# Attention and a top-2 mixture of experts on one core: where the last tiles are routed, who splits the last matrix, when the gates are computed, and products of ones at the start

## The chip, the cores and the metric

The kernel runs on one core of one Trainium2 chip. The metric is the device time of one execution in microseconds (us); of several runs the median is given. TensorE (PE) multiplies, VectorE (DVE) and ScalarE (ACT) work on SBUF and PSUM, GpSimd (POOL) works on SBUF and issues the DMAs with indices (scatter and gather), SyncE (SP) issues most of the other DMAs. Each engine runs its own instructions in the order in which the program writes them, and waits on semaphores.

## The reference

There are 1354 rows of 256 numbers. An attention layer whose scores get twice the matrix `adj` added is followed by a layer of 8 experts, of which each row uses two:

```python
x = x + softmax(q @ k.T * scale + adj + adj) @ v        # q, k, v from layernorm(x)
xf = layernorm(x)
scores = xf @ router_w + router_b
topk_p, topk_i = top_k(softmax(scores), 2)
h = xf @ w1[e] + b1[e]                                   # 256 -> 512, for the two experts e of a row
gated = silu(h @ wg[e] + bg[e]) * (h @ wv[e] + bv[e])    # 512 -> 512
y = gated @ w2[e] + b2[e]                                # 512 -> 256
x = x + sum over the two e of topk_p[e] * y
```

## The kernel before

**Precision.** Every factor of a product is split into a high part (a rounded copy, mostly by ScalarE) and the rest (a subtraction, `sub`, by VectorE or GpSimd), and three products are summed. Names end in `_hi` and `_lo` for the two.

**Start.** x, Wv, Wk, Wq and the biases are loaded. TensorE turns Wv and the bias rows, waits for Wq, and multiplies Wq with Wk (line 1018). Rows are normalised, turned, and become values and queries.

**The tile stage.** The rows are 11 tiles of 128 (`TILES = 11`). Step s of `tiles(s)` (s = 1 to 11, on TensorE, VectorE and ScalarE) handles the softmax and the mix of tile s-1 and the routing of tiles s-2 to s-4. In the same steps the experts' matrices are prepared: since h is linear in x, `w1[e] @ wg[e]` and `w1[e] @ wv[e]` are multiplied beforehand. There are 16 such matrices (`MATS = 16`), number j with two halves, `multiply(j, 0)` and `multiply(j, 1)`, each of four chunks of three products of 512 columns (line 997). For a matrix ScalarE makes the high part (`matrix_hi`), GpSimd the rest in four chunks (`chunk_lo`, line 592), VectorE the bias sums (`gather_bias`, line 1418, four instructions) and `keep_product` copies a result out.

**Routing of a tile t.** `normalise2(t)` (VectorE), `turn_xn2(t)` and `route(t)` (TensorE, lines 1213 and 1159), `choose(t)` (VectorE, the two experts), `rank(t)` (TensorE, lines 1182 and 1183: the place of each row in its expert's region; it needs `count_tile(t-1)` of GpSimd, line 609), `place_tile(t)` (VectorE, positions `posi`) and `scatter(t)` (GpSimd, two DMAs with indices, line 617, that write the rows to `expert_rows`). `count_tile(t)` needs `rank(t)`.

**After the last step** (from 230 us) there is a piece written out by hand: matrices 13, 14 and 15 (`LATE = 13`), mixed with the routing of tiles 8, 9 and 10. When all 22 scatters have landed, SP loads the first block of rows (`xblk`, line 518), TensorE turns it (`turn_rows(0)`, line 1282), ScalarE and VectorE split it (`bT_hi`, `bT_lo`).

**Tables.** VectorE computes, in small instructions that each wait for the one before (`table(...)`), the number of blocks of each expert, the row and expert of each block (`block_row`, `step_experts`), the softmax of the scores, positions for the end (`ypos_i`), then `row_count`, `needs` (how many blocks must be out before a tile's results can be fetched, lines 1719 to 1725) and the gates (`gate_weights`, lines 1729 to 1734). Then it increments `tables_done`, for which SP and GpSimd wait.

**Blocks.** The sorted rows are 29 blocks of 128 (`BLOCKS = 29`). Step s of `experts(s)` multiplies block s (line 1306), adds biases (VectorE, lines 1754 and 1762), turns the gated result of block s-1 and multiplies block s-2 with w2. VectorE's last instruction of step s is the `ysum` of block s-2 (line 1780), which ScalarE stores to `expert_out`. Meanwhile GpSimd splits the weights of the coming experts (`product_lo`, `down_lo`).

**End.** After the last expert's weights GpSimd runs a loop over k = 0, 1 and the 11 tiles: a gather DMA of the tile's results (line 723), which reads `needs` and waits until so many blocks are out; in between `add_first(t)` (lines 707 and 710) multiplies with the gate and adds, three tiles behind the gathers of k = 0. VectorE adds the second part (`add_second`, line 1743) behind its last `ysum`, and SP stores the output.

## Time and profile before

| | us |
|---|---|
| median of 3 runs | 422.5 (420.83 to 422.7) |
| the profiled execution, time | 422.16 |
| the same, span of the profile | 420.4 |
| start until the first scores | 0 to 50 |
| tile stage, 16.06 us a step in its middle | 50 to 230 |
| last matrices and last routing | 230 to 262 |
| blocks, 4.87 us each in their middle | 262 to 410 |
| last gathers and store | to 420.4 |

Lines of the profile have this form: start, duration, engine, line of the kernel, operation, output<-input, and in brackets how long the engine had been idle before and what released it. "issue" is time in which it waited for nothing that the profile shows; on GpSimd ahead of a gather it covers the reading of `needs`. An engine name with a q (POOLq, DVEq) is its sequencer: register loads and the issue of DMAs. [...]

### The profile page before, as it was taken

Reading aid. Unit: us, or ns where it says so; the run is one execution under the profiler, and the core shown is the slowest. Engines: PE = TensorE matmul, PEld = TensorE weight load, DVE = VectorE, ACT = ScalarE, POOL = GpSimd, SP = SyncE. Lnnn points to the kernel's source line nnn. Section 1 sums busy time; section 2 is a strip of 40 time slices with the busy share of each in tenths; the row PEclk is TensorE's granted clock in tenths of the full one; section 3 lists DMA queues with packets and bytes.
Section 4 is the critical chain, followed back from the end, with each engine's and each line's share of the span. In section 5 each row is a group of like instructions: output and inputs, shape, how many; then the busy total and the mean of one; then the engine's idle time right before and its main releaser. Section 6 shows DMA issues by size and latency. Waiting matters only on the chain.

```text
span 420.4 us, 8132 instructions
## 1 busy us (share of the span) xinstructions
PE 383.6 (91%) x2273; PEld 331.5 (79%) x2273; DVE 310.5 (74%) x737; ACT 178.5 (42%) x312; POOL 277.3 (66%) x303
## 2 busy tenths in 40 slices
PE   1899989999999999999999696799899999999980
PEld 1788869879889889899788475688788888888870
DVE  4686887977779889698896994577576766676754
ACT  1375584463653553554453362453233223333310
POOL 3743949977386596596597650896986740577771
PEclk9899999999999999999999998899999999999996
DMA  6871569878879789688769956547764722233245
GB/s 209 304 276 51 170 222 326 268 202 269 263 222 301 242 245 322 219 258 268 216 215 339 372 171 209 209 140 245 276 248 150 274 87 74 88 92 90 69 128 177
DMA packets 54485, 89.43 MB, mean 213 GB/s; under 512 B 4658, under 2 KB 34810, under 8 KB 53420
## 3 DMA queue, kind: packets, MB, share of 16 engines
q1 hardware_dynamic: 43044, 75.33, 53.6%
q10 hardware_dynamic: 8776, 8.03, 5.9%
q0 software_dynamic: 2624, 5.56, 4.5%
q8 instruction: 21, 0.34, 0.3%
q14 instruction: 20, 0.16, 0.1%
HBM read 56.13 MB, written 32.77 MB: 211 GB/s over the span
## 4 chain that ended last, share of the span: by engine, by line
PE 64%; DVE 12%; DMA 9%; issue 7%; POOL 4%; POOLq 1%; ACT 1%; DVEq 1%; ACTq 0%
PE ps L997 25%; PE ps L1306 19%; PE ps L1201 6%; DMA xblk<-expert_rows 3%; DVE acc L1418 3%; PE ps L1203 3%; PE ps L1149 2%; PE ps L1340 2%; DMA expert_out<-ysum 2%; PE ps L1282 1%; DMA picked<-expert_out,ypos_i 1%; PE ps L1051 1%; DMA expert_rows<-xn_all,posi_all 1%; POOL picked L723 1%; POOLq L720 1%
## 5 line engine op out<-in xcount | busy, mean ns | idle before, releaser
L592 POOL TENSOR_TENSOR lo<-raw,hi 128x512 fp32r<-128x512 f32 x62 | 80.9, 1333 | 53.1 <-DVE acc L1418 48.7
L1306 PE MATMUL ps<-weights,bT_hi 128*128 x232 | 73.2, 397 | 0.0
L997 PE MATMUL ps<-hi,w1T_lo 128*128 128x512 f32 x128 | 53.1, 414 | 1.1 <-DVE w1T_lo L1359 1.0
L1306 PE MATMUL ps<-weights,bT_lo 128*128 x116 | 49.2, 425 | 2.1 <-DVE bT_lo L1359 2.1
L997 PE MATMUL ps<-hi,w1T_hi 128*128 128x512 f32 x128 | 50.7, 396 | 0.0
L1306 PEld LDWEIGHTS ps<-weights,bT_hi 128*128 128x128 f32 x232 | 44.5, 192 | 7.8
L997 PE MATMUL ps<-lo,w1T_hi 128*128 128x512 f32 x128 | 50.4, 394 | 0.0
L1201 PE MATMUL ps<-v,pT_hi 128*128 128x256 f32 (+3 forms) x242 | 44.8, 286 | 0.7 <-DVE pT_lo L1359 0.7
L1754 DVE TENSOR_TENSOR ps<-ps,bias 128x512 f32<-128x512 f32 x29 | 20.3, 699 | 32.6 <-PE ps L1306 25.2
L1418 DVE SCALAR_TENSOR_TENSOR acc<-raw,b1T,acc 128x512 f32<-128x512 f32 x48 | 42.0, 874 | 1.4
L1306 PE MATMUL ps<-weights,gT_hi 128*128 x232 | 42.7, 282 | 0.0
L723 POOL DMA_INDIRECT picked<-expert_out,ypos_i x22 | 22.7, 1031 | 28.2 <-DMA expert_out<-ysum 20.7
L731 ACT ACTIVATE bT_hi<-ps 128x256 fp32r<-128x256 f32 x29 | 11.2, 385 | 70.4 <-PE ps L1282 70.4
L1201 PEld LDWEIGHTS ps<-v,pT_hi 128*128 128x128 f32 (+3 forms) x242 | 36.9, 186 | 0.9 <-DVE pT_lo L1359 0.9
L731 ACT ACTIVATE ring<-ps 128x512 f32<-128x512 f32 x28 | 16.7, 595 | 48.0 <-PE ps L997 46.5
L1306 PE MATMUL ps<-weights,gT_lo 128*128 x116 | 35.2, 304 | 1.5 <-DVE ysum L1780 1.5
L1306 PEld LDWEIGHTS ps<-weights,gT_hi 128*128 128x128 f32 x232 | 36.0, 190 | 0.0
L681 POOL TENSOR_TENSOR weights<-landed,weights 128x2048 fp32r<-128x2048 f32 x7 | 32.2, 4605 | 3.3 <-ACT weights L731 2.9
L1203 PE MATMUL ps<-v,pT_lo 128*128 128x256 f32 (+3 forms) x121 | 34.1, 282 | 0.0
L617 POOL DMA_INDIRECT expert_rows<-xn_all,posi_all x22 | 24.9, 1132 | 8.9 <-issue 4.8
L731 ACT ACTIVATE hi<-raw 128x2048 fp32r<-128x2048 f32 x16 | 30.4, 1899 | 0.0
L1359 DVE TENSOR_TENSOR pT_lo<-ps,pT_hi 128x512 fp32r<-128x512 f32 (+5 forms) x44 | 20.3, 502 | 12.5 <-ACT pT_hi L731 12.5
(226 smaller groups left out, 969.2 us busy)
## 6 DMA issues: line engine op xcount, KB each, us to landing
expert_rows<-zeros SPq DMA_DIRECT2D x11, 1024.0 KB, 10.4
raw<-in_L_ffn_wg SPq DMA_DIRECT2D x8, 1024.0 KB, 6.5
raw<-in_L_ffn_wv SPq DMA_DIRECT2D x8, 1024.0 KB, 7.4
products<-ring SPq DMA_DIRECT2D x28, 256.0 KB, 5.6
landed<-products SPq DMA_DIRECT2D x7, 1024.0 KB, 7.6
adj_sb<-in_adj SPq DMA_DIRECT2D x10, 677.0 KB
bias<-biases SPq DMA_DIRECT2D x8, 640.0 KB, 5.2
w1raw<-in_L_ffn_w SPq DMA_DIRECT2D x8, 512.0 KB, 5.3
```

The costliest lines, as they stand in the source:

```text
L592: G.tensor_tensor(lo[j % RAWS][:, k, :], raw[j % RAWS][:, k, :], r32(hi[j % HIS][:, k, :]), ALU.subtract).then_inc(m_lo, 1)
L617: pool.indirect_dma_start(out=xs, out_offset=bass.IndirectOffsetOnAxis(ap=posi_all[:n, t, k:k + 1], axis=0), in_=xn2_all[:n, t, :], in_off ...
L681: G.tensor_tensor(weights[:, e % SLOTS, AT_LO:AT_LO + C_SIZE], landed[:, e % SLOTS, AT_LO:AT_LO + C_SIZE], r32(weights[:, e % SLOTS, AT_HI ...
L723: pool.indirect_dma_start(out=picked[:n, t, k, :], out_offset=None, in_=ys, in_offset=bass.IndirectOffsetOnAxis(ap=ypos_i[:n, t, k:k + 1], ...
L731: return nc.scalar.activation(o, i, ACT.Copy)
L997: last = nc.tensor.matmul(o, a, b, start=begins and n == 0, stop=ends and n == len(m) - 1)
L1201: nc.tensor.matmul(ps[:n, MIX, 0:D], pT[0][:w, k, :n], v[:w, k, i, :], start=k == 0 and i == 1, stop=False)
L1203: last = nc.tensor.matmul(ps[:n, MIX, 0:D], pT[1][:w, k, :n], v[:w, k, 0, :], start=False, stop=k == TILES - 1)
L1306: last = nc.tensor.matmul(o, stationary[i][:, k, :], part(e, ats[j] + k * width, width), start=n == 0, stop=n == len(m) - 1)
L1359: return V.tensor_tensor(o, a, b, ALU.subtract)
L1418: V.scalar_tensor_tensor(acc[j % ACCS][:, :], buf[:, k, :], b1T[:, e * KH + k:e * KH + k + 1], first_row[:, :] if k == 0 else acc[j % ACCS ...
L1754: V.tensor_tensor(ps[:, BANK_G[s % 2], :], ps[:, BANK_G[s % 2], :], bias_part(e_gu, 0), ALU.add).then_inc(g_sum, 1)
```

## The change

1. Within step 11 TensorE routes tile 9 in the middle of `multiply(12, 1)`; before, it did so behind the step. The hand-written piece behind it turns and routes tile 10 earlier and ranks 9 and 10 at other places among the products; ScalarE's order there follows (`w1_hi` and `xn2T_part` ahead of `matrix_hi(15)`).
2. GpSimd counts tile 8 ahead of the scatter of tile 7, and no longer splits two chunks of matrix 15. VectorE splits all four, and does this and matrix 15's bias sums behind all routing.
3. TensorE multiplies three of four chunks of `multiply(15, 1)` ahead of `turn_rows(0)`.
4. VectorE waits for the first block's high part, and makes the rest of it, ahead of the gate maximum and the tables behind it. `tables_done` is incremented a first time behind `row_count`. `needs` and the gates are computed behind step 20 of the blocks, and `tables_done` is incremented a second time there. SP and GpSimd's weights wait for the first, GpSimd's loop of gathers for the second.
5. ScalarE's exponentials of the gates move behind `keep_product(31)`.
6. At the start TensorE multiplies 24 times ones by ones (128 by 128, into a bank that nothing reads from then), ahead of its wait for Wq.

```diff
+    WARM = 24
...
+                    if s == TILES:
+                        count_tile(TILES - 3)
                     scatter(s - 4)
-            count_tile(TILES - 3)
-
-            pool.wait_ge(m_hi, MATS)
-            pool.wait_ge(acc_done, KH * (MATS - 1) + 2)
-            for k in range(2):
-                chunk_lo(MATS - 1, k)
+
+            count_tile(TILES - 2)
             scatter(TILES - 3)
-            count_tile(TILES - 2)
             scatter(TILES - 2)
             scatter(TILES - 1)
...
+            pool.wait_ge(tables_done, 2)
 
             for k in range(TOPK):
                 for t in range(TILES):
...
+            for _ in range(WARM):
+                nc.tensor.matmul(ps[:, 0, 0:P], ones_r[:, :], ones_r[:, :], start=True, stop=True)
             pe.wait_ge(wqk_in, 32)
...
-                multiply(j, 1)
+                    multiply(j, 1, range(KH // 2))
+                    route(TILES - 2)
+                    multiply(j, 1, range(KH // 2, KH))
...
             rank(TILES - 3)
-            route(TILES - 2)
+            multiply(LATE, 0, range(1))
             turn_xn2(TILES - 1)
-            multiply(LATE, 0, range(KH // 2))
+            multiply(LATE, 0, range(1, KH - 1))
             route(TILES - 1)
-            multiply(LATE, 0, range(KH // 2, KH))
+            multiply(LATE, 0, range(KH - 1, KH))
             rank(TILES - 2)
-            multiply(LATE, 1, range(KH - 1))
+            multiply(LATE, 1)
             rank(TILES - 1)
-            multiply(LATE, 1, range(KH - 1, KH))
...
-            turn_rows(0)
-            pe.wait_ge(prod_done, 2 * LATE + 2)
-            multiply(LATE + 2, 1)
+            pe.wait_ge(prod_done, 2 * LATE + 2)
+            multiply(LATE + 2, 1, range(KH - 1))
+            turn_rows(0)
+            multiply(LATE + 2, 1, range(KH - 1, KH))
...
-            gather_bias(MATS - 1, range(KH // 2))
             choose(TILES - 2)
             place_tile(TILES - 3)
             w1_rest(LATE // 2 + 1, LATE % 2, COMB)
-            gather_bias(MATS - 1, (2,))
             choose(TILES - 1)
...
             place_tile(TILES - 2)
-            gather_bias(MATS - 1, (3,))
             place_tile(TILES - 1)
-            dve.wait_ge(m_lo, KH * (MATS - 1) + 2)
-            last_rest((2, 3))
+            gather_bias(MATS - 1)
+            dve.wait_ge(m_hi, MATS)
+            dve.wait_ge(m_lo, KH * (MATS - 1))
+            last_rest(range(KH))
...
             for s in range(BLOCKS + 2):
                 experts(s)
+                if s == BLOCKS - 9:
+
+                    gather_needs()
+                    gate_weights()
+                    dve.sem_inc(tables_done)
```

**TensorE, from the end of step 11.** `xn_all` turned is `turn_xn2`, the product with `rw` is `route`, those with `chosen` and `counted` are `rank`. Before:

```order
L1051 MATMUL ps<-ident,w1raw 128x128 x4
L1182 MATMUL ps<-chosen,tri 128x8
L1183 MATMUL ps<-counted,ones 128x8
L1159 MATMUL ps<-rw,xn2T 128x8 x2
L1213 MATMUL ps<-ident,xn_all 128x74 x2
L997 MATMUL ps<-hi_117,w1T_lo 128x512
```

Now:

```order
L1161 MATMUL ps<-rw,xn2T 128x8 x2
...
L1053 MATMUL ps<-ident,w1raw 128x128 x4
L1184 MATMUL ps<-chosen,tri 128x8
L1185 MATMUL ps<-counted,ones 128x8
L996 MATMUL ps<-hi_117,w1T_lo 128x512
L996 MATMUL ps<-lo_116,w1T_hi 128x512
L996 MATMUL ps<-hi_117,w1T_hi 128x512
L1215 MATMUL ps<-ident,xn_all 128x74 x2
```

The routing product of tile 9 stood directly ahead of the turning of tile 10; it now stands six products ahead of step 11's end, and three products of matrix 13 stand ahead of the turning.

**GpSimd, from the counting of tile 7.** `lo` is a split chunk of matrix 15, `expert_rows` a scatter. Before:

```order
L609 TENSOR_TENSOR counted<-counted,chosen 128x8
L617 DMA expert_rows<-xn_all,posi_all 12288x256 x2
L609 TENSOR_TENSOR counted<-counted,chosen 128x8
L592 TENSOR_TENSOR lo_124<-raw_123,hi_125 128x512 x2
L617 DMA expert_rows<-xn_all,posi_all 12288x256 x2
L609 TENSOR_TENSOR counted<-counted,chosen 128x8
L617 DMA expert_rows<-xn_all,posi_all 12288x256 x4
```

Now:

```order
L610 TENSOR_TENSOR counted<-counted,chosen 128x8 x2
L618 DMA expert_rows<-xn_all,posi_all 12288x256 x2
L610 TENSOR_TENSOR counted<-counted,chosen 128x8
L618 DMA expert_rows<-xn_all,posi_all 12288x256 x6
```

The two chunks are gone and all counting stands ahead of the last six scatters.

**VectorE, behind the first block's rest.** `beyond` and the gates stood between `row_count` (`rs<-passed`) and the first load of a block's expert. Before:

```order
L1359 TENSOR_TENSOR bT_lo<-ps,bT_hi 128x256
L1716 TENSOR_TENSOR passed<-tiles_to,ps 128x121 x2
L1718 TENSOR_REDUCE rs<-passed 128x22
L1719 TENSOR_TENSOR passed<-rs,thresholds 128x242
L1723 TENSOR_REDUCE rs<-passed 128x22
L1725 TENSOR_SCALAR needs<-rs,count 128x11 x2
L1729 TENSOR_REDUCE gate_s<-gate_e 128x11
```

They now stand behind the 21st step of the blocks (s = 20):

```order
L1772 TENSOR_TENSOR gated<-ps,silu 128x512
L1364 TENSOR_TENSOR gT_lo<-ps,gT_hi 128x512
L1784 ISA
L1784 TENSOR_TENSOR ysum<-ps,bias 128x256
L1726 TENSOR_TENSOR passed<-rs,thresholds 128x242
L1730 TENSOR_REDUCE rs<-passed 128x22
L1732 TENSOR_SCALAR needs<-rs,count 128x11 x2
L1736 TENSOR_REDUCE gate_s<-gate_e 128x11
```

Eleven instructions of tables moved from ahead of step 0 to behind step 20.

## Rows read from the trace of the kernel before

**Rows 1.** The page's head: the span of the profiled execution.
```profile
span 420.4 us, 8132 instructions
```
**Rows 2.** Timeline of POOL at the end (start, duration, idle before and its releaser).
```profile
362.27 0.95 POOL L723 DMA_INDIRECT picked<-expert_out,ypos_i  x1 [3.34 <-DMA expert_out<-ysum]
363.27 0.94 POOL L707 TENSOR_SCALAR picked<-picked,gates 128x256 f32<-128x256 f32 x1
364.30 0.73 POOL L710 TENSOR_TENSOR x<-x,picked 128x256 f32<-128x256 f32 x1
365.65 1.02 POOL L723 DMA_INDIRECT picked<-expert_out,ypos_i  x1 [0.61 <-issue]
...
410.78 1.42 POOL L723 DMA_INDIRECT picked<-expert_out,ypos_i  x1 [0.30 <-issue]
```
**Rows 3.** The 22 gathers of line 723: time from issue to landing.
```profile
DMA to landing us min/median/max: 2.7/2.9/5.6
```
**Rows 4.** Timeline of DVE: the tables, and the end of step 20 of the blocks.
```profile
245.58 0.24 DVE L1674 TENSOR_TENSOR over<-ps,thresholds 128x88 f32<-128x88 f32 x1
...
250.30 0.25 DVE L1694 TENSOR_REDUCE gate_s<-scores_all 128x11 f32<-128x88 f32 x1
...
252.09 0.18 DVE L1705 TENSOR_TENSOR ypos_i<-rs,pos_all 128x22 int32<-128x22 f32 x1
...
257.43 0.59 DVE L1716 TENSOR_TENSOR passed<-tiles_to,ps 128x121 f32<-128x121 f32 x2
...
258.49 0.41 DVE L1719 TENSOR_TENSOR passed<-rs,thresholds 128x242 f32<-128x242 f32 x1
...
261.59 0.24 DVE L1734 TENSOR_REDUCE gates<-gate_h 128x11 f32<-128x88 f32 x1
...
366.17 0.42 DVE L1780 TENSOR_TENSOR ysum<-ps,bias 128x256 f32<-128x256 f32 x1
```
**Rows 5.** The chain of waits from 205 to 300 us (start, duration, what).
```profile
248.46 5.32 DMA expert_rows<-xn_all,posi_all
253.80 2.04 DMA xblk<-expert_rows
```
**Rows 6.** Timeline of PE from 230 to 266 us, at its idle gaps.
```profile
233.47 0.32 PE L1213 MATMUL ps<-ident,xn_all 74*128 74x74 f32 x2 [1.31 <-issue]
...
238.29 0.17 PE L1182 MATMUL ps<-chosen,tri 128*128 128x8 bf16 x1 [1.22 <-DVE place_in L1536]
...
242.37 0.17 PE L1180 MATMUL ps<-late_hot,ones 128*128 128x22 bf16 x1 [1.64 <-POOL counted L609]
...
255.88 0.69 PE L1282 MATMUL ps<-ident,xblk 128*128 128x128 f32 x2 [3.27 <-DMA xblk<-expert_rows]
...
265.69 0.63 PE L1306 MATMUL ps<-weights,bT_lo 128*128 x1 [2.15 <-DVE bT_lo L1359]
```
**Rows 7.** Timeline of POOL and of DVE around the last scatters.
```profile
235.09 2.51 POOL L592 TENSOR_TENSOR lo<-raw,hi 128x512 fp32r<-128x512 f32 x2
...
244.55 1.95 POOL L617 DMA_INDIRECT expert_rows<-xn_all,posi_all  x1 [0.30 <-issue]
...
234.45 3.32 DVE L1523 TENSOR_SCALAR hot_all<-iota,pair 128x8 f32<-128x8 f32 x2
...
239.17 0.74 DVE L1418 SCALAR_TENSOR_TENSOR acc<-raw,b1T,acc 128x512 f32<-128x512 f32 x1
...
243.77 1.28 DVE L1359 TENSOR_TENSOR lo<-raw,hi 128x512 fp32r<-128x512 f32 x2
```
**Rows 8.** The 22 scatters of line 617: duration min/median/max in ns.
```profile
L617 POOL DMA_INDIRECT expert_rows<-xn_all,posi_all x22: 960/1068/1952, 120.8 to 248.5; - x22
```
**Rows 9.** The start: PE's timeline; DVE's; and a stretch (PE, PEld, DVE, ACT, POOL busy, PEclk, DMA, GB/s).
```profile
9.97 3.65 PE L1018 MATMUL ps<-wk_raw,wq_raw 128*128 128x258 f32 x8 [3.03 <-DMA wq_raw<-in_L_gnn_Wq]
...
14.95 0.15 DVE L1446 COPY bk_turned<-ps 128x4 f32<-128x4 f32 x1
...
16.80:20.00 3.20, 3.20 (x15) 2.90 (x16) 1.91 (x8) 1.16 (x3) 2.25 (x11) 0.50 0.99 337
```

More of the change, by code:

```diff
@@ L959, in _ @@
             keep_product(2 * MATS - 1)
+            act.wait_ge(gate_in, 1)
+            nc.scalar.activation(gate_e[:, :, :], gate_e[:, :, :], ACT.Exp).then_inc(gate_exp, 1)
             act.wait_ge(ys_cleared, 16 * CLEARS)
@@ L1692, in _ @@
             dve.wait_ge(experts_set, 2)
+            dve.wait_ge(bT_hi, 1)
+            sub(bT[0][1][:, :, :], ps[:, BANK_B, 0:D].rearrange("p (k n) -> p k n", n=P), r32(bT[0][0][:, :, :])
+                ).then_inc(bT_lo, 1)
             table(V.tensor_reduce(gate_s[:, 0, :], scores_all[:, :, :], AX_X, ALU.max))
@@ L1718, in _, with gather_needs @@
             table(V.tensor_reduce(row_count, until[:, :, :, :], AX_X, ALU.add))
-            table(V.tensor_tensor(beyond[:, :, :],
-                                  row_count.rearrange("p k (t a) -> p (k t) a", a=1)
-                                  .broadcast_to([P, TOPK * TILES, TILES]),
-                                  thresholds[:, 0:1, :].broadcast_to([P, TOPK * TILES, TILES]), ALU.is_gt))
-            table(V.tensor_reduce(block_count.rearrange("p k t -> p (k t)"), beyond[:, :, :], AX_X, ALU.add))
-            for k in range(TOPK):
-                table(V.tensor_scalar(needs[:, k, :], block_count[:, k, :], upto[:, E - 3 + k:E - 2 + k], None, ALU.add))
+            dve.sem_inc(tables_done)
+            def gather_needs():
+                table(V.tensor_tensor(beyond[:, :, :],
+                                      row_count.rearrange("p k (t a) -> p (k t) a", a=1)
+                                      .broadcast_to([P, TOPK * TILES, TILES]),
+                                      thresholds[:, 0:1, :].broadcast_to([P, TOPK * TILES, TILES]), ALU.is_gt))
+                table(V.tensor_reduce(block_count.rearrange("p k t -> p (k t)"), beyond[:, :, :], AX_X, ALU.add))
+                for k in range(TOPK):
+                    table(V.tensor_scalar(needs[:, k, :], block_count[:, k, :], upto[:, E - 3 + k:E - 2 + k], None, ALU.add))
             def gate_weights():
@@ L1734, in gate_weights @@
                     table(V.tensor_reduce(gates[:, k, :], gate_h[:, :, :], AX_X, ALU.add))
-            gate_weights()
-            dve.sem_inc(tables_done)
             def add_second(t):
@@ L1783, in _ @@
                 experts(s)
+                if s == BLOCKS - 9:
+                    gather_needs()
+                    gate_weights()
+                    dve.sem_inc(tables_done)
             for t in range(TILES):
```

16 lines of the change are left out of this document (6 added, 10 removed).

## The prediction, made before the changed kernel was run

> **What bounds the kernel now.** I read the page first, for the span of 420.4 us [rows 1]; the profiled execution took 422.16, so 1.76 us lie around the span, and the median of the runs shown is 422.5, 0.34 above it. Then I read the chain of waits backwards, and each engine's timeline where the chain changes engine. Three places matter.
>
> The end belongs to GpSimd. Its gather of tile 2 at 362.27 is the last that waits for a block to be stored (3.34 us of idle time). From there it never waits for anybody in earnest: a gather (1.02), two vector instructions of `add_first` (0.94 and 0.73) and 0.61 of reading `needs` repeat in 3.4 us a tile, then eight gathers follow in 1.25 us each, up to the last one at 410.78 [rows 2]. That is a chain of 48.5 us on GpSimd alone. The last gather lands 5.6 us after its issue, where the median is 2.9 [rows 3]; one addition and a store end the kernel.
>
> Between 230 and 266 us routing sets the time. TensorE has idle gaps of 1.31, 1.22 and 1.64 us in the routing, 3.27 ahead of the first block's rows and 2.15 ahead of the second block [rows 6]. The last scatter is issued at 248.46 and takes 5.32 to land, then the first rows take 2.04 [rows 5]. Behind these VectorE still has tables to do, until 261.83 [rows 4], before it touches block 0.
>
> At the start TensorE idles 3.03 us ahead of Wq [rows 9].
>
> **The change part by part.** I write X for how much earlier the blocks run.
>
> *Routing and the last matrix.* The three gaps on TensorE are 4.2 us together [rows 6]. The first is gone if tile 9 is routed within step 11: its choice follows VectorE's normalisation at once, not behind two bias sums. The second came from VectorE, whose `hot_all` took 3.32 us for what are two small instructions, just while GpSimd split its two chunks (2.51 us from 235.09) [rows 7]; those chunks are gone from GpSimd. The third was the count of tile 9 behind the scatter of tile 8; it now stands ahead. So the last positions come some 4 us sooner. GpSimd then has six scatters in a row. An undisturbed one costs 1.07 and 0.30 between two [rows 7, 8]: 1.4 each, and by the order of waits the first can be issued at about 236.6 (tile 9's rank, at 238.29, moves to 235.8 when the first two gaps go, and the count follows), so the last at 236.6 + 5 x 1.4 = 243.6, 4.9 earlier than now. But VectorE does the whole last matrix just then: four bias sums of 0.74 and four subtractions of 0.64 (half of 1.28) [rows 7], 5.5 us in which both engines read SBUF. The one scatter that ran beside two such subtractions took 1.95 [rows 7, 8]. Four scatters so disturbed cost 4 x 0.9 = 3.6 more, and the gain would be 1.3. I take 3.8, nearer to the first, since half of the 22 scatters took 1.07 or less although VectorE worked beside most of them [rows 8]; bounds 1.3 and 4.9. VectorE's own work stays covered: 4 x 0.74 + 4 x 0.64 behind the last position near 240 ends by 246, and its tables begin at 245.58 now [rows 4], so they begin about where they did and end ahead of the first rows as before. TensorE would reach `multiply(15, 0)` 4.2 us sooner than before, at an estimated 245, when its first chunks are split.
>
> [...]
>
> *Three chunks ahead of the first rows.* Nine products of 0.23 us fill 2.1 of the 3.27 idle us before the rows [rows 6]. That alone gives nothing at block 1, which waited for VectorE.
>
> *Tables.* Behind `bT_lo` of block 0 VectorE had 1.06 us of tables up to 258.49 and 3.34 more up to 261.83. Now the 2.0 us from `gate_s` to `ypos_i` (250.30 to 252.27) stand behind it, the 1.06 stay, and the 3.34 go [rows 4]: 1.3 us gained for block 1 and all behind it. The exponentials have VectorE's tables to hide behind.
>
> *Start.* The ones begin at 6.9 us (9.97 - 3.03). The cold products' spacing is bounded by the row of line 1018: 3.65 us for eight records of more than twice the columns, so 0.1 to 0.23 us each and 2.6 to 5.5 us for 24; the upper end would be 2.5 us past Wq. But the product of Wq and Wk is read by VectorE at 14.95 and not sooner, since VectorE is busy until then [rows 9], so 1.3 us of this are hidden. What may be gained is clock. [...] I take +0.2, bounds -1.2 and +1.6.
>
> [...]
>
> So X = 3.8 + 1.3 + 0.2 = 5.3 us, bounds about 2.5 and 8.5 (the upper if the last scatter also lands sooner than in 5.32, since fewer stores compete).
>
> *Needs and gates behind step 20.* This is where I see the cost. `needs` is read ahead of every gather. VectorE's step 20 ends at 366.17 + 0.42 = 366.59 [rows 4]; in the changed kernel at 366.59 - X. The eleven moved instructions take 3.34 us there as before: `tables_done` gets its second increment at 369.93 - X. Then GpSimd reads `needs` (0.61) and issues tile 0, and two spacings of 1.3 later tile 2, at 373.1 - X. Before, that gather was at 362.27. The chain of 48.5 us behind it has no slack, so the last gather is later by 10.9 - X = 5.6 us. Blocks 21 and 22 get VectorE's work up to 3.3 us late; that may cost TensorE as much, but GpSimd, whose chain ends later, nothing as long as the blocks stay ahead of its gathers.
>
> *Tail.* Behind the last gather a part comes back. VectorE has then been free for some us, adds each tile as it lands, and the first large store is out before the last gather is issued, so that may land like the others: 5.6 - 2.9 = 2.7 at most [rows 3], 0 at least, I take 1.2.
>
> Sum: 420.4 + 5.6 - 1.2 = 424.8 of span, and 426.6 with the 1.76 around it. Against the median that is 4.1 us or 1.0% more.
>
> **Rivals.** *The front gives back nearly what the gates take.* With X = 8 and 2 us in the tail: 422.16 + 2.9 - 2 = 423.1. For it speaks that TensorE's gaps sum to over 9 us [rows 6]; against it that the scatters and their landing, 5.32, stay serial. Anything up to 424.6 belongs here.
>
> *Faster.* One mechanism: the blocks are so much earlier that GpSimd is released in time. Its place is the wait of GpSimd for the second increment; it decides from X = 10.9, where tile 2's gather is issued at 362.27 as before; with X at that point and 2 us in the tail it gives 420.2. It would take all three routing gaps, the 3.27, the clock at the start and again at block 1, together.
>
> *The scatters are held up.* VectorE's two-input instructions stretch them, X = 2.5 or less: 422.16 + 8.4 - 1.2 = 429.4 or a bit below. The row of 1.95 speaks for it.
>
> *The change doesn't do what it says:* TensorE's gaps stay since the next wait in the line (GpSimd's count, VectorE's choice) takes their place. X is then the 1.3 of the tables and the time 430.6.
>
> **How the numbers follow.** My forecast, 424.6 to 428.6 about 426.6, gets 0.64; the front nearly balancing 0.19; faster 0.05; scatters held up 0.09; no gain in routing 0.03. 0.5% is 2.1 us, about what a measurement of this kernel can tell from no change; so faster means below 420.4 and slower above 424.6: 0.05, 0.19, 0.76. The range leaves out most of the faster case and the last one: 423.2 to 429.2.
>
> **What would show it.** In the changed profile: no gap above 0.5 us between TensorE's routing of tiles 9 and 10; the last scatter issued near 244.7; block 1's first product near 260.4; scatters above 1.3 us beside VectorE's sums. At the end, a GpSimd that idles from the last weights to about 365 and is released by VectorE's sequencer, not by a store, its tile 2 gather near 368, last gather near 416, with VectorE through with its last `ysum` long before. The prediction is wrong if the first gathers start before VectorE's step 20 is over, if they start later but the chain of 3.4 us a tile is shorter than before, or if block 1 starts before 257.

## The result, and the profile after

The changed kernel takes 429.49 us, the median of four runs (427.77 to 431.63); the kernel before took 422.6 beside it (420.83 to 424.97). The ratio is 1.016, 95% interval 1.011 to 1.021, so it is slower. I had forecast slower and 426.6, with a range up to 429.2. The median is 2.9 us above the forecast and 0.3 outside the range. Medians here and below are of all executions; the ratios leave out those that lie over 1.5% above the fastest of the same kernel. The profiled execution of after took 431.63, the longest of the four; a second profiled execution of the same kernel took 429.49 with a span of 427.8, and I read both.

The head of the page, and VectorE behind step 20 of the blocks (start, duration, idle before and its releaser), against [rows 1, 4]:

```profile
span 429.8 us, 8183 instructions
```
```profile
363.13 0.42 DVE L1784 TENSOR_TENSOR ysum<-ps,bias 128x256 f32<-128x256 f32 x1
363.47 0.40 DVE L1726 TENSOR_TENSOR passed<-rs,thresholds 128x242 f32<-128x242 f32 x1
...
366.55 0.24 DVE L1741 TENSOR_REDUCE gates<-gate_h 128x11 f32<-128x88 f32 x1
368.40 0.70 DVE L1758 TENSOR_TENSOR ps<-ps,bias 128x512 f32<-128x512 f32 x1 [1.60 <-issue]
```

GpSimd's gathers in the same trace, and how long they took to land, against [rows 2, 3]:

```profile
368.62 1.01 POOL L722 DMA_INDIRECT picked<-expert_out,ypos_i  x1 [30.18 <-issue]
369.95 0.97 POOL L722 DMA_INDIRECT picked<-expert_out,ypos_i  x1 [0.31 <-issue]
371.22 0.96 POOL L722 DMA_INDIRECT picked<-expert_out,ypos_i  x1 [0.30 <-DMA expert_out<-ysum]
...
420.23 1.48 POOL L722 DMA_INDIRECT picked<-expert_out,ypos_i  x1 [0.40 <-issue]
```
```profile
DMA to landing us min/median/max: 2.7/2.8/5.5
```

GpSimd idles 30.18 us. The row names no releaser, but the wait for the second increment stands right ahead of this gather, and the gather follows the end of VectorE's tables (366.79) by 1.83 us, as in four other traces with late tables; so the tables let it go, not a store. Tile 2's gather comes 8.95 us later than before, the last one 9.45, and the span is 9.4 longer. The chain between the two is 49.01 us (48.51 before).

The front did become shorter. The last scatters on GpSimd, and VectorE's last matrix beside them, against [rows 7]:

```profile
239.77 0.96 POOL L618 DMA_INDIRECT expert_rows<-xn_all,posi_all  x1 [0.30 <-issue]
241.03 1.57 POOL L618 DMA_INDIRECT expert_rows<-xn_all,posi_all  x1 [0.30 <-issue]
242.91 1.67 POOL L618 DMA_INDIRECT expert_rows<-xn_all,posi_all  x1 [0.31 <-issue]
```
```profile
239.84 2.33 DVE L1423 SCALAR_TENSOR_TENSOR acc<-raw,b1T,acc 128x512 f32<-128x512 f32 x3
242.08 2.49 DVE L1364 TENSOR_TENSOR lo<-raw,hi 128x512 fp32r<-128x512 f32 x4
```

The last scatter is issued at 242.91 instead of 248.46 [rows 5], 5.55 us sooner. Block 1's first product starts at 259.95 instead of 265.69 [rows 6], and `ysum` of step 2 at 269.31 instead of 276.62. Then the lead of 7.3 us shrinks: by 0.9 until step 7, by 2.0 in step 8 (a stall of 3.5 against 1.5 before), by 1.3 more behind it, and at step 20 it is 3.04 us (363.13 against 366.17). The chain of waits of after at step 8 (start, duration, what):

```profile
282.28 7.13 DMA expert_out<-ysum
...
290.84 7.60 DMA xblk<-expert_rows
```

A store took 7.13 us; ScalarE waits for it before the next store, and the load of rows behind that was issued at 290.84 and took 7.60. TensorE idled 3.7 us for it (1.3 in the trace of before). In the second execution of after the lead was 5.4 us at step 2 (271.23), this stall was 2.5 us, and step 20's `ysum` starts at 361.08, a lead of 5.09:

```profile
361.08 0.42 DVE L1784 TENSOR_TENSOR ysum<-ps,bias 128x256 f32<-128x256 f32 x1
```
```profile
366.56 1.02 POOL L722 DMA_INDIRECT picked<-expert_out,ypos_i  x1 [29.97 <-issue]
367.89 0.98 POOL L722 DMA_INDIRECT picked<-expert_out,ypos_i  x1 [0.31 <-issue]
369.17 0.96 POOL L722 DMA_INDIRECT picked<-expert_out,ypos_i  x1 [0.30 <-DMA expert_out<-ysum]
```

One wait in the front was new. ScalarE (first fence) holds `sum_hi(15)` behind `keep_product(28)`, which waits for a store, and VectorE (second) idles for it ahead of its tables, which begin at 249.32 instead of 245.58 [rows 4]:

```profile
245.76 0.60 ACT L730 ACTIVATE ring<-ps 128x512 f32<-128x512 f32 x1 [3.43 <-DMA products<-ring]
246.26 1.90 ACT L730 ACTIVATE weights<-landed 128x2048 fp32r<-128x2048 f32 x1
248.06 0.62 ACT L730 ACTIVATE acc_hi<-acc 128x512 fp32r<-128x512 f32 x1
```
```profile
248.71 0.69 DVE L1364 TENSOR_TENSOR acc_lo<-acc,acc_hi 128x512 fp32r<-128x512 f32 x1 [4.14 <-ACT acc_hi L730]
249.32 0.24 DVE L1678 TENSOR_TENSOR over<-ps,thresholds 128x88 f32<-128x88 f32 x1
```

### The profile page after: what moved, and what is told of

Its sections match the earlier page's. It is cut to its first block, busy times and chain, and to the rows that moved or that the text cites. A ratio compares the mean times of both kernels' runs of the same rounds, so it can differ in the third digit from the quotient of the medians.

```text
span 429.8 us, 8183 instructions
## 1 busy us (share of the span) xinstructions
PE 386.0 (90%) x2297; PEld 334.3 (78%) x2297; DVE 305.6 (71%) x739; ACT 178.6 (42%) x312; POOL 274.3 (64%) x301
## 4 chain that ended last, share of the span: by engine, by line
PE 64%; DMA 16%; DVE 7%; issue 5%; POOL 3%; ACT 1%; SPq 1%; ACTq 1%; POOLq 1%; DVEq 0%
PE ps L996 24%; PE ps L1311 20%; PE ps L1203 5%; DMA products<-ring 5%; DMA xblk<-expert_rows 5%; DMA expert_out<-ysum 4%; PE ps L1205 3%; PE ps L1151 2%; DVE acc L1423 2%; PE ps L1345 2%; DMA picked<-expert_out,ypos_i 1%; PE ps L1015 1%; PE ps L1286 1%; DMA bias_rows<-in_L_gnn_bq 1%; PE ps L1053 1%
## 5 line engine op out<-in xcount | busy, mean ns | idle before, releaser
L593 POOL TENSOR_TENSOR lo<-raw,hi 128x512 fp32r<-128x512 f32 x60 | 78.3, 1336 | 52.8 <-DVE acc L1423 48.7
L996 PEld LDWEIGHTS ps<-hi,w1T_lo 128*128 128x128 f32 x128 | 24.1, 188 | 5.8 <-DVE w1T_lo L1364 1.3
```

What stands on the lines that cost most here:

```text
L593: G.tensor_tensor(lo[j % RAWS][:, k, :], raw[j % RAWS][:, k, :], r32(hi[j % HIS][:, k, :]), ALU.subtract).then_inc(m_lo, 1)
L996: last = nc.tensor.matmul(o, a, b, start=begins and n == 0, stop=ends and n == len(m) - 1)
```

## The experiments

All ratios are against runs of the kernel before on the same chip. The rows come from several chips, on which the kernel before took 422.6 to 424.25 at the median, so two experiments of different chips are best compared by their ratios; their medians can differ by a microsecond or two for that alone. The last four columns are read from the profiled execution of each: `ysum` of step 20, the gathers of tile 2 and of the last tile, the span.

| kernel | median us | ratio (95%) | step 20 | tile 2 | last | span |
|---|---|---|---|---|---|---|
| before | 422.5 | 1 | 366.17 | 362.27 | 410.78 | 420.4 |
| before, again | 421.45, one run | | 365.73 | 361.83 | 410.40 | 419.7 |
| after | 429.49 | 1.016 (1.011 to 1.021) | 363.13 | 371.22 | 420.23 | 429.8 |
| after, again | 429.49, one run | | 361.08 | 369.17 | 418.16 | 427.8 |
| e1 tables ahead, first attempt | 429.88 | 1.016 (1.009 to 1.023) | 374.18 | 370.26 | 418.93 | 428.5 |
| e2 late tables alone | 431.90 | 1.022 (1.015 to 1.029) | 366.36 | 374.54 | 423.52 | 432.8 |
| e3 behind step 12 | 424.47 | 1.002 (0.996 to 1.007) | 366.51 | 362.70 | 411.15 | 420.6 |
| e4 no ones | 429.75 | 1.013 (1.002 to 1.025) | 360.44 | 368.53 | 417.51 | 426.8 |
| e5 tables as before | 421.12 | 0.994 (0.990 to 0.998) | 366.10 | 362.18 | 411.19 | 420.2 |
| e6 spread | 419.70 | 0.991 (0.987 to 0.994) | 363.75 | 359.83 | 408.65 | 418.5 |
| e7 spread, sum first | 418.76 | 0.989 (0.983 to 0.994) | 362.57 | 358.65 | 407.21 | 416.8 |
| e8 spread, rows first | 418.80 | 0.988 (0.982 to 0.995) | 360.98 | 358.34 | 406.90 | 417.4 |
| e9 combined | 415.33 | 0.981 (0.978 to 0.985) | 355.44 | 352.86 | 401.87 | 413.5 |
| e12 GpSimd waits | 421.98 | 0.998 (0.995 to 1.002) | 364.12 | 361.11 | 409.56 | 419.7 |
| e13 second store last | 431.64 | 1.017 (1.011 to 1.023) | 360.76 | 368.86 | 417.87 | 429.3 |
| e14 needs ahead | 422.64 | 0.998 (0.995 to 1.001) | 362.06 | 358.15 | 412.05 | 420.9 |
| e15 combined, store last | 418.16 | 0.987 (0.982 to 0.991) | 355.93 | 353.46 | 402.42 | 415.2 |

Wherever the order of the end is left alone, the span is tile 2's gather plus 57.9 to 59.1 us (60.6 in e9): the chain in the prediction. Where `needs` and the gates both stand behind step 20, tile 2's gather comes 8.1 to 8.2 us behind the start of step 20's `ysum`; everywhere else it comes 2.5 to 3.9 us ahead of it.

**Late tables alone (e2).** The kernel before, with `needs` and the gates moved:

```diff
+            pool.wait_ge(tables_done, 2)
...
             table(V.tensor_reduce(row_count, until[:, :, :, :], AX_X, ALU.add))
...
+            dve.sem_inc(tables_done)
...
-            gate_weights()
-            dve.sem_inc(tables_done)
...
                 experts(s)
+                if s == BLOCKS - 9:
+
+                    gather_needs()
+                    gate_weights()
+                    dve.sem_inc(tables_done)
```

> The kernel before, with one edit: needs and gates move behind step 20 of the blocks, with the second increment of tables_done there (exponentials and the first block's rest stay where they were). Theory 1: blocks start up to 3.3 us sooner (X between 1 and 3.3), step 20 ends at 363.3 to 365.6, the tables 3.4 later, GpSimd's first gather 1.8 behind them and tile 2 at 371.2 to 373.5 against 362.27: last gather at 419.7 to 422, time 429 to 433. Theory 2: GpSimd's release is not what sets the end, and the earlier blocks bring it down: 420 to 422.5, or unchanged.

431.90 against 424.25 for before beside it: the late place of `needs` and the gates costs, alone, the whole loss and perhaps more (1.022 against 1.016, intervals that overlap). Blocks start 3.7 us sooner (`ysum` of step 2 at 272.90), a stall of 4.3 us in step 8 takes that away, and the gathers follow the tables (1.83 us). Theory 1 holds in its mechanism and its time. Its places do not: it had step 20 over by 365.6 and the last gather at 422 at most, and they came at 366.78 and 423.52, since it had no term for the stall; this profiled execution (434.54) was also the longest of the five.

**Tables back (e1, then e12 and e5).** e1 moves the calls in front of block 0:

```diff
+            gather_needs()
+            gate_weights()
+            dve.sem_inc(tables_done)
+
             def add_second(t):
...
                 experts(s)
-                if s == BLOCKS - 9:
-
-                    gather_needs()
-                    gate_weights()
-                    dve.sem_inc(tables_done)
```

GpSimd's `down_lo(0)` still waits for the first increment only.

> The changed kernel, with needs and gates computed ahead of block 0 again, so that both increments of tables_done stand there; all other parts of the change stay. Theory 1 (the gathers' release sets the end): GpSimd's gather of tile 2 waits for a store again, at 362.27 less what the blocks are earlier at step 20. That was 3.0 us in the changed kernel (ysum at 363.13 against 366.17); with the 3.3 us of tables ahead of block 0 part of it goes, 1 to 3 are left. Last gather near 408 to 410 instead of 420.2, time 419.5 to 422, some 8 to 9 us below the changed kernel. Theory 2 (the loss lies in the block stage and in the slower landing of DMAs, the place of the tables matters little): 427 or more, with the last gather behind 417.

429.88. The number is theory 2's, but neither theory's reason holds: gathers are released by stores again (idle time 3.52 us ahead of tile 2), but the stores are 8 us late. VectorE (first fence) and GpSimd (second):

```profile
256.12 6.26 DVE L1732 TENSOR_SCALAR needs<-rs,count 128x11 int32<-128x11 f32 x2
262.42 0.24 DVE L1736 TENSOR_REDUCE gate_s<-gate_e 128x11 f32<-128x88 f32 x1
262.69 0.23 DVE L1737 RECIPROCAL gate_s<-gate_s 128x11 f32<-128x11 f32 x1
262.96 1.80 DVE L1738 TENSOR_TENSOR gate_e<-gate_e,gate_s 128x88 f32<-128x88 f32 x1
```
```profile
255.23 2.66 POOL L689 TENSOR_TENSOR weights<-landed,weights 128x1024 fp32r<-128x1024 f32 x1 [11.45 <-DVEq L1723]
257.85 4.50 POOL L679 TENSOR_TENSOR weights<-landed,weights 128x2048 fp32r<-128x2048 f32 x1
262.31 2.33 POOL L689 TENSOR_TENSOR weights<-landed,weights 128x1024 fp32r<-128x1024 f32 x1
```

Two instructions for `needs` that take 0.50 us together elsewhere ended only when GpSimd's long one did (262.38 and 262.35), and `gate_e` ended with the next (264.76 and 264.64). The first increment had let GpSimd start on weights beside them. e12 lets it wait for the second, on top of e1:

```diff
-            pool.wait_ge(tables_done, 1)
+            pool.wait_ge(tables_done, 2)
             down_lo(0)
```

> The first attempt (needs and gates ahead of block 0) with one edit: GpSimd waits for the second increment of tables_done, not the first, ahead of down_lo(0). Theory A (GpSimd's subtraction of weights holds up VectorE's small instructions with SBUF operands): the instructions for needs take 0.5 us instead of 6.26, gate_e 0.25 instead of 1.80, ysum of step 2 comes 6 to 8 us sooner than at 280.76, time 420 to 424. Theory B (VectorE waited for ScalarE's exponentials or something else): unchanged, 428 to 431.

421.98; the pair for `needs` took 0.50 us, `gate_e` 0.25, and step 2's `ysum` came at 273.39. Theory A holds. Against after (1.016) the ratio is 0.998, and the two kernels differ only in the place of `needs` and the gates and in what GpSimd waits for. e5 undoes items 4 and 5 as a whole (the place of `bT_lo` goes back too, not shown here):

```diff
-            pool.wait_ge(tables_done, 2)
...
             down_hi(1)
+            act.wait_ge(gate_in, 1)
+            nc.scalar.activation(gate_e[:, :, :], gate_e[:, :, :], ACT.Exp).then_inc(gate_exp, 1)
...
             table(V.tensor_reduce(row_count, until[:, :, :, :], AX_X, ALU.add))
-            dve.sem_inc(tables_done)
...
+            gather_needs()
+            gate_weights()
+            dve.sem_inc(tables_done)
...
-                if s == BLOCKS - 9:
...
```

> The changed kernel with items 4 and 5 of the change undone as a whole: VectorE's tables, needs and gates in the order of before, one increment of tables_done for which GpSimd waits ahead of down_lo(0), and the exponentials where they stood. (In the first attempt GpSimd was released after the first increment, ahead of needs and gates; there one of VectorE's two small instructions for needs took 6.26 us for the pair beside GpSimd's long ones and all blocks came 8 us late.) Theory 1: the front brings the blocks 2 to 4 us forward of before, the store that releases tile 2's gather is out at 358 to 361, and the time is 418.5 to 424, clearly below the changed kernel's 429.5. Theory 2: the front's edits bring nothing, or the DMA stalls behind step 7 take it: 424 to 427. Theory 3: the place of the tables doesn't matter: 429 or more.

421.12, 0.6% below before: the rest of the change is a gain, and items 4 and 5 cost 8.4 us by the medians, 2.2% (some 9 us) by the ratios. The time is in theory 1's range; tile 2's gather, at 362.18, is not (358 to 361), because the stall in step 8 was 4.9 us in the profiled execution and took nearly all of a lead of 5.1.

**Behind step 12 (e3), and only the gates late (e14).**

```diff
-                if s == BLOCKS - 9:
+                if s == BLOCKS - 17:
```

> The changed kernel, with needs and gates behind step 12 instead of step 20; all else stays. Theory 1: the second increment comes near 330, ahead of all gathers, and these start when their stores are out, at 362.27 less the 1 to 3 us that the blocks are still earlier; the last gather at 408 to 410, time 419 to 422. The insertion costs TensorE 1.9 us once, as behind step 20, where it idled 1.91 us. Theory 2 (late tables cost nothing): 427 or more.

424.47, 5 us better than after but above the range of 419 to 422, and with a wide spread (420.15 to 431.77): gathers follow the stores, yet the step behind the tables took 9.8 us instead of 4.9. `needs` took 2.08 us (0.50 in after) beside GpSimd's weights, and VectorE idled 1.60 without a releaser behind the tables, as behind step 20. In e14 `needs` stands ahead of block 0 and GpSimd waits ahead of its first `add_first` only:

```diff
+                if t == 0:
+                    pool.wait_ge(tables_done, 2)
                 pool.wait_ge(gathered[t][0], 16)
...
-            pool.wait_ge(tables_done, 2)
...
+            gather_needs()
+            dve.sem_inc(tables_done)
...
-                    gather_needs()
                     gate_weights()
```

> The changed kernel with needs computed ahead of block 0 again (GpSimd and SyncE are released behind it), and only the gates behind step 20; GpSimd waits for them ahead of its first add_first. Theory 1 (the wait ahead of the first gather is the one that cost): gathers 0 to 2 are released by stores, tile 2's near 357 to 360; then GpSimd waits for the gates until about 365, multiplies and adds (1.7 us) and reads needs (0.6), so tile 3's gather comes near 367.5 instead of 374.6, and the last near 413: time 421.5 to 424.5. Rival (the gates alone cost nearly as much): tile 3's gather behind 371, 427 or more.

422.64, as expected. GpSimd there:

```profile
358.15 0.95 POOL L722 DMA_INDIRECT picked<-expert_out,ypos_i  x1 [3.90 <-DMA expert_out<-ysum]
364.46 0.94 POOL L707 TENSOR_SCALAR picked<-picked,gates 128x256 f32<-128x256 f32 x1 [5.36 <-DVEq L1793]
```

Tile 2's gather is 13 us sooner than in after; the wait for the gates gives 5.36 us back. That wait ends 0.17 us behind VectorE's last table (364.29), where in after the first gather came 1.83 us behind it.

**The tables spread (e6).** One of the eleven instructions a step, s = 7 to 17:

```diff
                         r32(bT[(s + 1) % 2][0][:, :, :])).then_inc(bT_lo, 1)
+                if FIRST_LATE <= s < FIRST_LATE + len(late):
...
+                    table(late[s - FIRST_LATE]())
...
                 if 0 <= s < BLOCKS:
                     dve.wait_ge(u_mm, s + 1)
```

> The changed kernel, with the eleven late instructions of tables spread over steps 7 to 17 of the blocks, one in each, at the place where VectorE idles 0.42 us ahead of the sum with the U products; gates first, needs last, when GpSimd is through with the weights. Theory 1: they cost nothing there; where they stood in one piece VectorE's step took 3.3 us longer behind step 20 and 4.9 behind step 12. Blocks stay 3 to 7 us ahead of before at step 20, gathers wait for stores and not for VectorE, tile 2 at 356 to 360, the last gather at 405 to 409, time 415 to 420.5. Theory 2 (the late start of the gathers wasn't what cost): 424 or more.

419.70, ratio 0.991: faster than after and than before. Theory 1's times and places hold, but not that the tables cost nothing. VectorE and GpSimd:

```profile
329.19 4.39 DVE L1731 TENSOR_TENSOR passed<-rs,thresholds 128x242 f32<-128x242 f32 x1
```
```profile
328.72 4.60 POOL L679 TENSOR_TENSOR weights<-landed,weights 128x2048 fp32r<-128x2048 f32 x1
```

An instruction of 0.40 us (363.47 in after) stood until GpSimd's was over (333.58 and 333.32).

**ScalarE's order (e7, e8), on top of e6.**

```diff
+            sum_hi(MATS - 1)
             keep_product(2 * LATE + 2)
             slot_hi(1)
-            sum_hi(MATS - 1)
```

and for e8, where the load of rows goes ahead of the store of block s - 3:

```diff
+                if s + 3 < BLOCKS:
+                    load_rows(s + 3)
                 if 0 <= s - 3 < BLOCKS:
...
                     act.dma_start(ys[span(b, P), :], ysum[:, b % YSUMS, :]).then_inc(y_out, 16)
-                if s + 3 < BLOCKS:
-                    load_rows(s + 3)
```

> The same as the spread one, with ScalarE's sum_hi(15) ahead of keep_product(28) and slot_hi(1). In the changed kernel ScalarE waited there 3.43 us for a slot of the ring that a slow store held, sum_hi(15) ran at 248.06, and VectorE idled 4.14 us, so that its tables began at 249.32 instead of 245.58. Theory A: this wait is on the path of the blocks: tables at 244.5 to 246, first product of block 0 up to 2 us earlier, and 1 to 3 us off the time of the spread one. Theory B: the first block waits for TensorE's own products and registers (2.03 us idle without a releaser) and the product of the scatters, and nothing is gained: within 1 us of the spread one.

> The same as the spread one, with ScalarE issuing the load of block s + 3's rows ahead of the store of block s - 3 instead of behind it. In the changed kernel a store took 7.13 us, the next store waited for it, the load of rows stood behind that (issued at 290.84 instead of some 288), took 7.60, and TensorE idled 3.7 us. Theory A: the wait for the store holds the load up; with the load first the stall at step 8 shrinks by 1.5 to 4 us, TensorE's idle time for xblk is below 1.5 in total, time 1 to 3 us below the spread one. Theory B: the loads are slow because the DMA engines are full (7.6 us against 2.2), and the order changes less than 1 us.

e7: tables begin at 244.12 instead of 246.84, but VectorE then waits 2.81 us for the first block's high part, and `bT_lo` comes at 250.96 instead of 251.25. Step 2's `ysum` stands at 267.14 in both. So the new wait on ScalarE isn't worth more than 0.3 us in these traces; the medians (418.76 and 419.70) have overlapping intervals. e8: step 8 took 6.6 us instead of 9.3, and the trace has no idle time of TensorE for `xblk` (4.8 us in e6). As to `xblk` theory A holds in the trace. In time the gain is unclear (418.80): another small table (L1727, 0.24 us in e6) took 4.09 us beside GpSimd's weights, so that step 9 took 7.8 us instead of 5.0, and the two steps together as long as in e6.

**Combined (e9).** Both orders of ScalarE, and the tables at steps 15 to 19, where GpSimd is all but through with weights (its last piece ends at 332.08):

```diff
+                if t == 0:
+                    pool.wait_ge(tables_done, 3)
                 pool.wait_ge(gathered[t][0], 16)
...
+            LATE_AT = {15: (0, 2), 16: (2, 4), 17: (4, 6), 18: (6, 8), 19: (8, 11)}
```

> The spread kernel with both later edits (sum_hi(15) ahead of keep_product(28); loads of rows ahead of stores) and with the late tables at steps 15 to 19 of the blocks, needs first, gates last, with a third increment of tables_done for which GpSimd waits ahead of its first add_first. By steps 15 to 19 GpSimd is through with the weights. Theory A (VectorE's instructions with two SBUF operands stand still while GpSimd's subtraction of weights runs; in the three spread kernels that took 3.4 to 4.4 us for L1731 and in one 4.09 for L1727): no late table takes over 0.5 us here, TensorE idles 3 to 4 us less in steps 8 to 15, tile 2's gather at 352 to 356, time 58.3 + 1.8 behind it, 412 to 416.5. Theory B (GpSimd's gathers or the DMA set the end anyway): 417 to 419.5.

415.33, ratio 0.981: 7.8 us below before and 14 below after, the best version by its median. The seven instructions of the gates took 0.23 to 0.26 us each, the pair for `needs` 0.49, and only `beyond`, at 328.96, stretched, to 0.84. Tile 2's gather is at 352.86. Theory A holds but for that 0.84, though the last gather landed only after 7.54 us; in the other traces the slowest gather took 4.8 to 6.5.

**The ones (e4).** `WARM = 0`.

> The changed kernel without the 24 products of ones (WARM = 0); all else stays. By the traces of both kernels the ones took 5.38 us from 7.06 on, the product of Wq and Wk came 2.27 us later (12.24 against 9.97), and the stretch of half clock at 16.8 to 20.0 was gone; queries began 0.17 us sooner. Theory A: without the ones the clock falls again at about 16.8, the queries begin at 23.17 and the end moves by less than 0.5 us (428.5 to 430.5). Theory B: the ones hold the clock up and gain more further on: 431 or more. Theory C: they cost, and the time is 428 or less.

429.75 (four executions, 425.85 to 432.83) against 429.49, ratio 1.013 against 1.016: no difference that the runs can tell, and the queries begin at 23.34; theory A fits, but so wide a spread would hide a microsecond. In its start the granted clock falls again, to 0.72, less than in before (0.50; 1.00 in after); stretch of the start, columns as in [rows 9], where PEclk is the granted clock of TensorE as a share of its full value:

```profile
16.80:20.00 3.20, 3.20 (x21) 3.02 (x20) 2.28 (x8) 1.21 (x4) 2.25 (x11) 0.72 1.02 322
```

**The tail (e13, e15).** The second large store behind the last addition, in after and in e9:

```diff
-                sp.wait_ge(added, t + HALF)
+                sp.wait_ge(added, HALF if t == 0 else TILES)
```

> The changed kernel; SyncE issues the second large store of the output (tiles 5 to 9, 640 KB) behind VectorE's last addition instead of behind the last but one. Theory A (this store holds up the last gather, which stands in the same DMA engines): the last gather lands 2.7 to 3.2 us after its issue instead of 5.5, so VectorE's last addition comes 2.4 us sooner; the large store then ends last, issued some 1.5 us later than now, and the end is 0 to 2 us sooner (428 to 429.5). Theory B (the landing is slow for its own reason, the last tile or the place at the end): it lands after 5 us or more, and the time is 1 to 3 us longer.

> The combined kernel (415.33 us) with the second large store behind VectorE's last addition. Its last gather was issued at 401.87 and took 7.54 us to land, beside that store. Theory A: it lands in about 3, the additions end near 405.5, the store is issued there and ends the kernel, 1 to 3 us sooner: 412 to 414.5. Theory B: the landing stays long and the store is later: 416 or more.

Theory A falls in both: the last gather still lands after 4.81 and 6.21 us (5.48 and 7.54 with the store where it was). The store is later, and from the last gather to the end of the span it is 11.4 us instead of 9.6 in after, and 12.8 instead of 11.6 in e9. The medians are 2.1 and 2.8 us higher, but on another chip; by the ratios (1.017 against 1.016, 0.987 against 0.981) neither loss is clear of the noise. Why this gather lands slowly stays open.

**The same kernels again.**

No edit; both kernels as they are.

> The changed kernel once more, to see how far the place of VectorE's step 20 moves between executions of the same kernel. Theory 1: whatever it is, tile 2's gather is issued 8.1 us behind the start of step 20's ysum (0.4 for it, 3.2 of tables, 1.8 to the first gather, 2.6 to tile 2's), and the span is that gather plus 58.3. The stall of TensorE at step 8 lies between 1.5 and 5 us. Rival: the gather comes at the same time, whatever the blocks do.

> The kernel before once more, for the same. Theory 1: tile 2's gather waits for a store and is issued within 1 us of 3.9 us ahead of step 20's ysum; the span is that gather plus 58.1. The stall at step 8 (6.37 us for a step of 4.87 in the trace of before) may be up to 5 us here.

Both as expected: tile 2's gather 8.09 behind and 3.90 ahead of step 20's `ysum`. The time of that step moved by 2 us between two executions of after. The stall in step 8 of before was 1.5 us in the first and 0.4 in the second.

## Why the prediction was right in its direction and short in its size

**What held.** Eleven moved instructions take 3.32 us (3.34 foreseen), tiles 0 to 2 are 2.60 apart, GpSimd is released by VectorE and not by a store, the chain behind is as long as before but for 0.5. e2 (only the late tables added) and e12 (only they taken back, with GpSimd's wait) show this as the cause and not only as a reading; e5, e9 and e14 agree. With GpSimd's two chunks gone, each `hot_all` pair of tiles 9 and 10 took 0.36 us in after, where that of tile 9 had taken 3.32, as foreseen. The rivals "nearly balances", "faster" and "no gain in routing" are out. "The scatters are held up" named 429.4, nearly the measured median, but for a reason that isn't there: the last scatter came sooner than in my own sum. That its number fits is chance. X was 5.3 in the working; the two executions of after have 3.0 and 5.1 at step 20, and the 5.1 is near it by luck: in that execution the lead was 6.5 us at the last scatter (241.94), 5.4 at step 2 and 5.1 at step 20, so a larger gain in front and losses that the working didn't have nearly cancel.

**The routing term (3.8 us) was too small.** The last scatter came 5.55 sooner, beyond my upper bound of 4.9. From VectorE's normalisation of tile 10 to the last scatter it is 20.45 to 20.76 us in the three traces with the old routing (before twice, e2) and 14.92 to 15.25 in all others, so the term is some 5.5. The first of the six was issued at 235.95 and not 236.6, and they stood 1.26 to 1.88 us apart, 1.39 in the mean, where I had 1.4 for undisturbed ones. Four ran beside other work of VectorE, two of them beside its bias sums, at 0.96 to 0.98 us; only the last two took 1.57 and 1.67, and the last two of before (1.36 and 1.34) were long too, beside small tables only. My lower bound took the one scatter of 1.95 beside two subtractions [rows 7] as the measure for four beside sums and subtractions; the scatter at 239.77 ran in 0.96 us beside such sums. Long instructions of VectorE stand instead beside GpSimd's subtractions of weights: `gate_e` in e1 and the comparison in e6 (1.80 us instead of 0.25, 4.39 instead of 0.40).

**VectorE's own place.** The step "they begin about where they did" failed: the tables began 3.7 us later (249.32), behind a wait for ScalarE that the working didn't have. By e7 it cost next to nothing, since the first block's rows were waited for anyway.

**Where that gain went.** The failed assumption is that X, once gained, stays until step 20. About step 8 a store takes 7.13 us, and the rows of a coming block wait behind it on ScalarE's queue. The stall in step 8 was 3.5 us in the profiled execution of after, 2.5 in the second, 4.3 in e2, 4.9 in e5, 1.6 in e4, and 1.5 and 0.4 in the two of before. The working had no term for it. e8, e9 and e15 show that the order on the queue has to do with it: with the load first TensorE doesn't idle for `xblk` in step 8, which takes 4.9 us in e9 and 5.1 in e15. Why the stores are slow just there is not shown. It isn't only that the blocks run ahead: in e1 they were 4 us behind before's at step 2, a store took 7.21 us, and step 8 took 10.8.

**The terms of the end.** These are the steps of the prediction that failed for the median. The second execution of after took 429.49, as long as the median, with a span of 427.8, and the working gives 424.8:
- The step "Then GpSimd reads `needs` (0.61)" failed. From the end of the tables (366.79) to the first gather (368.62) it is 1.83 us, in after, in its second execution, in e2, e4 and e13 alike (1.82 to 1.83). The 0.61 in [rows 2] stands behind a vector instruction and the 0.31 between the first gathers behind a gather, so I read them as what sticks out behind the work ahead, which no run tests. +1.2.
- "Tail": 1.2 us were to come back. The last gather lands after 5.48 and 5.54 us, as before [rows 3]. The first large store was indeed out early (415.35, the gather at 420.23), but that changed nothing. +1.2.
- The chain is 49.0 instead of 48.5. In after two of the last eight spacings are 1.73 and 1.34 instead of 1.25. +0.5.
- X was 0.2 less. Together 3.1, and 424.8 + 3.1 = 427.9.

In the first profiled execution X at step 20 was another 2.1 less (3.0), and that is all of its 2.0 us more of span (429.8).

**Start.** In the first pair of traces +0.2 came true: the ones took 5.38 us (foreseen 2.6 to 5.5), the product of Wq and Wk came 2.27 us later, the slow stretch was gone, queries began at 23.00 instead of 23.17. The other traces say that this pair shows too little. In the thirteen with the ones the queries begin between 21.84 and 23.04, in the four without (before twice, e2, e4) between 23.17 and 24.91. So the ones bring about 1 us at the queries, within my bounds but not +0.2, and it lasts through the tile stage: VectorE normalises tile 10 from 226.64 to 227.86 on with them, from 228.01 to 229.84 on without. At the end of the kernel no run shows it. The stretch of [rows 9] in after, granted clock 1.00:

```profile
16.80:20.00 3.20, 3.20 (x29) 3.02 (x28) 2.43 (x8) 1.76 (x6) 2.24 (x11) 1.00 0.94 318
```

In this stretch the granted clock is 1.00 in all thirteen traces with the ones, and 0.50, 0.70 and 0.72 in three of the four without (before, e2, e4); e4 differs from after in the ones alone. Why the clock falls no run shows. In the fourth, the second execution of before, the row gives 1.00 (first fence). Yet its products of 258 columns stand 0.21 us apart until 22.5, as in the stretch of 0.50 in the first; at 1.00 in after they stand 0.12 apart. There I go by the products and the late queries (second fence):

```profile
16.80:20.00 3.20, 3.20 (x16) 2.91 (x16) 1.36 (x5) 0.61 (x2) 2.25 (x11) 1.00 1.03 366
```
```profile
18.89 0.42 PE L997 MATMUL ps<-wvT_hi,xT_lo 128*128 128x258 f32 x1
19.11 0.42 PE L997 MATMUL ps<-wvT_lo,xT_hi 128*128 128x258 f32 x1
...
24.91 0.39 PE L997 MATMUL ps<-xT_hi,wqk_lo 128*128 128x512 f32 x1
```

I saw at most 1.6 us to gain, half of the 3.2 us at a granted clock of 0.50 in [rows 9]. From that I took 0.2, since the clock stood at 0.50 there although TensorE had worked for 3.65 us from 9.97 on. The 0.2 was a choice between bounds, and apart from the first pair (0.17) no run shows it; over all traces about 1 came.

## What to carry to other kernels

Before you move small work off a busy stage, ask which engine reads its result first and when that engine was free before; here 3.3 us of tables put a chain of 48.5 us back by 7 to 9. Put such work in pieces into idle places of the loop, and where GpSimd is not in a long subtraction on SBUF: in e6 a comparison of 0.40 us took 4.39 beside one of 4.60, in e9, moved to where GpSimd was all but through, 0.84. And when a stage is pulled forward, look at the queue it runs into: in after a load of rows stood behind a wait for a store of 7.13 us, TensorE idled 3.7 us for it in step 8, and 2.0 of the 7.3 us gained in front went there; with the load ahead of the store (e8, e9) TensorE didn't idle for it in that step.

## What the runs showed of the hardware that I had not expected

In eight traces a small VectorE instruction on SBUF, or a pair of them, took far longer than elsewhere and ended 0.03 to 0.3 us behind the GpSimd subtraction that ran beside it. Its time there, and without such a neighbour:

| trace | VectorE's instruction | us | elsewhere |
|---|---|---|---|
| before (twice), e2 | pair of comparisons (`hot_all`) | 3.32 | 0.36 in after |
| e1 | pair of additions (`needs`) | 6.26 | 0.50 in e12 |
| e1 | multiplication (`gate_e`) | 1.80 | 0.25 in e12 |
| e3 | pair of additions (`needs`) | 2.08 | 0.50 in after |
| e6 | comparison (`beyond`) | 4.39 | 0.40 in after |
| e7 | comparison (`beyond`) | 3.40 | 0.40 in after |
| e8 | comparison (`beyond`) | 4.11 | 0.40 in after |
| e8 | multiplication (`gate_e`) | 4.09 | 0.24 in e6 |

Not each one beside such a subtraction was held. In e1 the comparison of `beyond` (255.23) and the reduction behind it (255.68) took 0.41 us each, while a subtraction of GpSimd ran from 255.23 on for 2.66; another reduction (262.42) took 0.24 and the reciprocal (262.69) 0.23 beside the one from 262.31. A block's sum from PSUM in e6 (313.53) took 0.70 beside one of 4.62, as without. What decides between the two is not shown.

A wait without a visible releaser, of 1.60 us, stands on VectorE behind the tables between two steps in seven traces: behind step 20 in after (both executions), e2, e4, e13 and e14, behind step 12 in e3. In the first five of these it stands beside 1.83 us on GpSimd. My reading of both, small reads by the sequencer that other work no longer covers, is not shown: no experiment takes the reads away. e14 bears on it: the release itself took 0.17 us there, where GpSimd goes on to a vector instruction and reads no `needs`, so some 1.7 of the 1.83 lie between the release and the gather.
